# Cross-attention and a routed feed-forward: a changed order of small steps on VectorE and ScalarE, and identity products on TensorE

### What is the reference?

```python
def proj(x, W, bias):
    y = (x @ W.T + bias).reshape(b, s, H, dk, M)
    return jnp.transpose(y, (0, 2, 1, 3, 4))
def interfere(x):
    return x + 0.1 * amp[0] * jnp.einsum('bhsdi,hij->bhsdj', x, interference)
qh, kh, vh = (interfere(proj(...)) for q, k, v)      # q from layernorm(x), k and v from ctx
scores = jnp.einsum('bhqdm,bhkdm->bhqkm', qh, kh) / math.sqrt(dk)
weights = jax.nn.softmax(scores, axis=3)
out = jnp.einsum('bhqkm,bhkdm->bhqdm', weights, vh)
x = x + out.reshape(b, s, dm) @ Wo.T + bo
h = _layernorm(x)
out = h @ W.T + b
probs = softmax(h @ gate_w.T + gate_b); rank = RANKS[argmax(probs)]
x = x + out + (h @ A[:rank].T) @ B[:, :rank].T
```

### What was edited?

Seven edits. In the middle groups o1 and c0 change places in unit 1, and in unit 4 the division comes ahead of h's low parts. In group 0 the layer norm of group 1 is made in two parts: its four small steps after unit 2's maximum, its application after unit 3's. In the last group ScalarE's turn and masks of units 2 and 4 come behind the first fills of the next unit, VectorE takes xt's low part ahead of unit 5's maximum, and unit 7's division, f3, the turn's low part, f2 and the routing stand in a new order. TensorE multiplies the identity with itself, into banks that nothing reads, 6 and 8 times at the start and 8 and 5 times around h1 in the tail.

```diff
--- before.py
+++ after.py
@@ -65,7 +65,7 @@
     EARLY = ("O0", "H0")
 
     SLOTS = ((("o0",), ("v1",), ("c1", "x0"), ("q0",), ("q1",), ("xa",), ("k3", "xt"), ("f2",)),
-             (("v0",), ("c0", "o1"), ("x1", "k0"), ("k1",), ("h0", "h1"), ("k2",), ("f0", "f1"), ("f3",)))
+             (("v0",), ("o1", "c0"), ("x1", "k0"), ("k1",), ("h0", "h1"), ("k2",), ("f0", "f1"), ("f3",)))
     ZERO_SLOTS = ((("Wo0", "v0"), ("v1",), ("c0", "c1"), ("k0",), ("q0",), ("q1",), ("k3",), ("Wf2",)),
                   (("Wo1",), ("Wo2", "Wo3"), ("Wf0",), ("x0", "x1"), ("k1",), ("k2",), ("Wf1",), ("Wf3",)))
     LAST_SLOTS = ((("o0",), ("v1",), ("h0",), ("h1",), (), ("xt", "f0"), ("f1",), ("X0", "f2")),
@@ -639,6 +639,8 @@
                 if parts[-1] == M + 1:
                     last.then_inc(masked, 1)
 
+            TURNED_LATE = (2, 4)
+
             def seeds(it, u):
 
                 g = it.g
@@ -657,6 +659,11 @@
                     seeds(it, u)
                     for name in it.slots[0][u]:
                         do_fill(it, name)
+                    if it is FINAL and u - 1 in TURNED_LATE:
+                        turn_out(g * UG + (u - 1), (u - 2) % 2, (u - 2) // 2)
+                        masks(it, u - 1)
+                    if it is FINAL and u == 2:
+                        seed_rstd(1, g - 1, (1,), 1)
                     if u == 2:
                         masks(it, 1)
                     for name in it.slots[1][u]:
@@ -669,11 +676,13 @@
                                          s_exp[:].rearrange("p a b c n -> p (a b c n)"), ACT.Exp, scale=SCALE)\
                         .then_inc(exp_done, 1)
                     first = isinstance(g, int) and g == 0 and u == 0
+                    if it is FINAL and u in TURNED_LATE:
+                        continue
                     if not first and not last_unit:
                         pu = (u - 1) % UG
                         turn_out(g * UG + u, pu % 2, pu // 2)
-                    if it is FINAL and u in (0, 1):
-                        seed_rstd(1, g - 1, (u,), u)
+                    if it is FINAL and u == 0:
+                        seed_rstd(1, g - 1, (0,))
                     elif it is FINAL and u == 5:
                         seed_rstd(1, g, (0,), 1)
                     if u != 1:
@@ -957,10 +966,6 @@
                 if it is ZERO and u == 0:
                     dve.wait_ge(x_loaded, (g + 2) * 16)
                     ln_stats(0, g + 1, x_sb)
-                elif it is ZERO and u == 2:
-                    ln_rstd(0, g + 1)
-                    dve.wait_ge(fill_done, it.done(it.names[0]))
-                    ln_apply(0, g + 1, x_sb, xn)
                 elif u == 2 and it.post:
                     x1_made(it, "o0", "o1")
                     ln_stats(1, g - 1, x1)
@@ -982,6 +987,12 @@
                     elif u == 6:
                         ln_rstd(1, it.g, (0,), 1)
                         ln_apply(1, it.g, x1, hn, (0,), 1)
+                if it is ZERO:
+                    if u == 2:
+                        ln_rstd(0, it.g + 1)
+                    elif u == 3:
+                        dve.wait_ge(fill_done, it.done(it.names[0]))
+                        ln_apply(0, it.g + 1, x_sb, xn)
                 if it is ZERO or not it.prep:
                     return
                 if u == 0:
@@ -994,19 +1005,21 @@
                 g = it.g
                 for u in range(UG):
 
+                    if it is FINAL and "xt" in it.slots[0][u]:
+                        do_fill(it, "xt")
                     dve.wait_ge(scores_done, g * UG + (u + 1))
                     nc.vector.tensor_reduce(top[:, :, 0:2 * M],
                                             s_max[:].rearrange("p r k m s -> p r (k m) s"), AX.X, ALU.max)\
                         .then_inc(max_done, 1)
                     turned = not (isinstance(g, int) and g == 0 and u < 2)
-                    turn_first = u == 1 or it is FINAL and u == 5
+                    turn_first = u == 1 or it is FINAL and u in (5, 7)
                     if turned and turn_first:
                         turn_lo(g * UG + (u - 1), u % 2, (u - 2) % UG // 2)
                     next_x(it, u)
                     after_shift = [name for name in it.slots[0][u]
                                    if name[0] == "f" or it is ZERO and name == "v0" or it is FINAL and name == "h1"]
                     for name in it.slots[0][u]:
-                        if name not in after_shift:
+                        if name not in after_shift and not (it is FINAL and name == "xt"):
                             do_fill(it, name)
 
                     dve.wait_ge(max_turned, g * UG + (u + 1))
@@ -1022,10 +1035,17 @@
                         ln_apply(1, g - 1, x1, hn, (1,), 1)
                     if it is FINAL and u == LAST_ROUTED:
                         routing(it)
-                    turns_next = any(name in ("x0", "x1", "h0", "h1", "H0") for name in it.slots[1][u])
+                    turns_next = any(name in ("x0", "x1") for name in it.slots[1][u])
                     if turns_next:
                         for name in it.slots[1][u]:
                             do_fill(it, name)
+                    if it is FINAL and u == UG - 1:
+                        out_norm(g * UG + u)
+                        do_fill(it, "f3")
+                        turn_lo(g * UG + u, 0, BG - 1)
+                        do_fill(it, "f2")
+                        routing(it, "X0")
+                        continue
                     for name in after_shift:
                         do_fill(it, name)
                     if turned and not turn_first:
@@ -1040,13 +1060,10 @@
                     if not turns_next:
                         for name in it.slots[1][u]:
                             do_fill(it, name)
-                    if "X0" in it.slots[0][u]:
-                        routing(it, "X0")
                     if urgent:
                         norms(it, u)
 
             run_groups(iteration)
-            turn_lo(NG * UG - 1, 0, BG - 1)
             out_norm(NG * UG)
             turn_lo(NG * UG, 1, BG - 1)
             do_fill(FINAL, "T0")
@@ -1070,11 +1087,18 @@
             mm, tr = nc.tensor.matmul, nc.tensor.transpose
             pe.wait_ge(ident_made, 1)
 
+            def stay_warm(bank, times):
+
+                for _ in range(times):
+                    mm(bank[:, 0:P], ident[:], ident[:], start=True, stop=True)
+
+            stay_warm(attention_bank(2), 6)
             pe.wait_ge(spread_made, 1)
             pe.wait_ge(inter_loaded, 16 * (HB + 1))
             mm(o_ps[:, 0:KC * M], spread, inter_raw[:].rearrange("p k j -> p (k j)"), start=True, stop=True)\
                 .then_inc(inter_spread, 1)
 
+            stay_warm(attention_bank(3), 8)
             pe.wait_ge(mix_made, 1)
 
             def weights(w, name):
@@ -1316,7 +1340,9 @@
             pe.wait_ge(bank_drained[FINAL.bank("T0")], FINAL.drained("T0"))
             for j in range(TT):
                 out_lora(j, attention_bank(j)).then_inc(final_done, 1)
+            stay_warm(turn, 8)
             do_fill(AFTER, "h1")
+            stay_warm(turn, 5)
             do_fill(AFTER, "xa")
             pe.wait_ge(bank_drained[AFTER.bank("h1")], AFTER.drained("h1"))
             out_products(2, attention_bank(2))
```

### Where does the old version spend its time?

One profiled execution on the slowest core, in us unless ns is written; L12 is line 12 of the kernel. 1 busy time (PEld: TensorE's weight loads), 2 busy tenths in 40 slices (PEclk: granted clock), 3 DMA queues, 4 the chain that ended last, 5 costly groups with the idle time before them and its releaser, 6 DMA issues.

```text
span 533.3 us, 16029 instructions
## 1 busy us (share of the span) xinstructions
PE 498.2 (93%) x7018; PEld 435.3 (82%) x7018; DVE 401.9 (75%) x946; ACT 239.4 (45%) x515; POOL 143.3 (27%) x126
## 2 busy tenths in 40 slices
PE   4998699999999999999999999999999999977985
PEld 4986597779987889789987989788987988766865
DVE  4668956987878877986878877886888786886753
ACT  1553554535532664346433663355425563263311
POOL 1168204142121604051231504070323303050010
PEclk9999989999999999999999999999999999998987
DMA  7901200010010200120010200120010001000011
GB/s 241 340 5 41 69 12 3 1 59 25 1 42 2 82 1 2 41 81 2 2 42 4 78 2 2 41 80 3 2 41 3 2 2 42 1 1 2 2 41 39
DMA packets 12636, 19.77 MB, mean 37 GB/s; under 512 B 3540, under 2 KB 3540, under 8 KB 12568
## 3 DMA queue, kind: packets, MB, share of 16 engines
q1 hardware_dynamic: 9344, 12.47, 7.1%
q10 hardware_dynamic: 3224, 6.29, 3.5%
HBM read 14.57 MB, written 4.19 MB: 35 GB/s over the span
## 4 chain that ended last, share of the span: by engine, by line
PE 76%; DVE 13%; ACT 5%; DMA 2%; issue 1%; POOL 1%; DVEq 0%; ACTq 0%; SPq 0%
PE fill L1095 40%; PE s_exp L1300 9%; PE o_ps L1235 6%; PE o_ps L1242 4%; PE s_exp L1297 3%; PE turn L1275 3%; DVE v_blk L804 2%; DVE rden L931 2%; PE s_max L1259 2%; PE fill L1159 2%; ACT hT_xbo L541 2%; ACT actT_hi L542 1%; PE s_max L1088 1%; PE fill L1107 1%; DVE actT_lo L767 1%
## 5 line engine op out<-in xcount | busy, mean ns | idle before, releaser
L668 ACT ACTIVATE prob<-s_exp 128x1024 f32<-128x1024 f32 x64 | 65.9, 1030 | 161.2 <-PE s_exp L1300 161.2
L430 POOL TENSOR_TENSOR k_top<-qk,chan_mask 128x1024 fp32r<-128x1024 f32 x31 | 58.8, 1896 | 172.7 <-ACT qk L548 147.4
L998 DVE TENSOR_REDUCE top<-s_max 128x16 f32<-128x1024 f32 x64 | 77.7, 1214 | 12.7 <-PE s_max L1259 12.3
L1300 PE MATMUL s_exp<-qk_masked 64*128 64x128 f32 x1024 | 72.2, 281 | 0.0
L483 POOL TENSOR_TENSOR x_y<-x_y,bf_row 128x512 f32<-128x512 f32 x16 | 20.5, 1281 | 175.1 <-DVE x_y L881 139.9
L931 DVE RECIPROCAL rden<-o_ps 128x128 f32<-128x128 f32 x64 | 61.1, 954 | 5.0 <-PE o_ps L1242 3.8
L1300 PEld LDWEIGHTS s_exp<-qk_masked 64*128 64x128 f32 x1024 | 63.2, 190 | 0.0
L1013 DVE TENSOR_SCALAR shift<-turn 128x128 bf16<-128x128 f32 x64 | 18.5, 289 | 50.2 <-PE turn L1275 49.9
L619 ACT ACTIVATE qk_masked<-qk,chan_mask 128x256 f32<-128x256 f32 x124 | 55.6, 498 | 0.0
L548 ACT ACTIVATE qk<-fill,bqk 128x256 f32<-128x256 f32 x64 | 28.5, 471 | 46.4 <-PE fill L1095 46.4
L1235 PE MATMUL o_ps<-prob,ones 128*32 128x128 f32 x1024 | 42.1, 283 | 3.7 <-DVE o_sb L933 2.2
(11 more groups left out here) (183 smaller groups left out, 1228.1 us busy)
## 6 DMA issues: line engine op xcount, KB each, us to landing
c_in<-in_ctx_dram SPq DMA_DIRECT2D x7, 512.0 KB, 3.6
x_in<-in_x_dram SPq DMA_DIRECT2D x7, 512.0 KB, 3.5
out_dram<-x_y SPq DMA_DIRECT2D x7, 512.0 KB, 2.8
qk<-in_L_xattn_Wk_dram ACTq DMA_DIRECT2D x1, 1024.0 KB, 6.2
qk_masked<-in_L_xattn_Wq_dram ACTq DMA_DIRECT2D x1, 1024.0 KB, 9.8
v_blk<-in_L_xattn_Wv_dram ACTq DMA_DIRECT2D x1, 1024.0 KB, 13.6
hT_xbo<-in_L_xattn_Wo_dram ACTq DMA_DIRECT2D x1, 1024.0 KB, 16.1
x_y<-in_L_ffn_W_dram ACTq DMA_DIRECT2D x1, 1024.0 KB, 19.7
```

The source lines that it names most:

```text
L430: nc.gpsimd.tensor_tensor(k_top[b % 2][:], k_sb[par][:, :, toks].unsqueeze(2).broadcast_to([P, KC, M, S]), chan_mask[:].unsqueeze(1).unsqu ...
L668: nc.scalar.activation(prob[:].rearrange("p a b c n -> p (a b c n)"), s_exp[:].rearrange("p a b c n -> p (a b c n)"), ACT.Exp, scale=SCALE)\
L998: nc.vector.tensor_reduce(top[:, :, 0:2 * M], s_max[:].rearrange("p r k m s -> p r (k m) s"), AX.X, ALU.max)\
L1300: last = mm(s_exp[:, r, kbl, mp, :], k_chan[b % 2][rows, kb, 2 * mp:2 * mp + 2].rearrange("p m s -> p (m s)"), q_par[b % 2][rows, kb].rear ...
```

### How long did it take before?

| | |
|---|---|
| time, median of 3 runs | 530.79 us (529.85 to 535.62) |
| the profiled execution: its time, its span | 535.08 us, 533.3 us |
| TensorE matmul busy | 498.2 us (93%) |
| VectorE, ScalarE, GpSimd busy | 401.9 us (75%), 239.4 us (45%), 143.3 us (27%) |
| TensorE busy, granted clock, 100 to 470 us | 365.81 of 370 us, 1.00 |
| TensorE busy, granted clock, 40 to 100 us (group 0) | 52.06 of 60 us, 0.94 |
| TensorE busy, granted clock, 470 to 500 us (last group) | 23.67 of 30 us, 0.94 |
| granted clock 512 to 514 us, 522 to 526 us (tail) | 0.50, 0.50 |
| VectorE in group 0, chain of waits from 60.16 us to unit 3's maximum at 64.06 us | four small steps of the norm 1.41, 0.97, 0.18, 0.17 us, apply 1.00 us |

### What happened to the run time?

Change in run time: -2.6%.

The changed kernel takes 518.68 us (median of 4 runs, 518.39 to 519.24) where the kernel before took 532.88 us beside it (4 runs, 529.85 to 535.62): a ratio of 0.9735, 95% interval 0.9688 to 0.9783. The profiled execution took 518.42 us, with a span of 516.5 us; the one of before had 533.3 us. Its own time, 535.08 us, lies at the slow end of the runs before, so the difference of the two traces, 16.8 us, is larger than that of the medians, 14.2 us.

The account below looks back on a forecast made before the run. TensorE, busy 93% of the span, was taken to bound the kernel. Gains of 1 + 2 + 6 + 3 + 2.5 + 2 = 16.5 us, less 2.3 us, gave 516.5 us, 511 to 523 in 8 of 10 cases.

Parts of the forecast that it names:

- allowance of 2.3 us: Whole kernel: 2.3 us taken off the summed gain of 16.5 us for waits that reappear on VectorE.
- the gain lies where TensorE idles: Outside 100 to 470 us, where TensorE is 98.9% busy: removed waits mostly pay twice, through the half-speed stretch that follows.
- Last group, predicted 3 us: Last group: taking xt's high part before a turn and three masks on ScalarE gives 1.8 plus 1.2 us.
- Unit 7, predicted 2.5 us: Last group's unit 7: routing delays o's low part, a 2.00 us wait then half speed; gain 1.5 plus 1.0 us.
- Group 0, predicted 6 us: Group 0: norm split over two units, small steps away from GpSimd's masking, gives 3 us of waiting and 3 of clock.
- Start, predicted 2.0 us: Start: identity products in waits that exist anyway give 2.0 us if they raise the clock before 8.1 us.
- Tail, predicted 2.0 us: Wait before h1: identity products keep the tail warm; routing on VectorE then ends last, so 2.0 of 3.3 us remain.
- Middle groups, predicted a gain of 1 us: Between 100 and 470 us: exchange and division can only remove part of some 4 us idle; 1 us counted.
- way to a slower kernel: Six middle groups: VectorE's order delays shift or maximum about 0.7 us each, half-speed identity products delay weights; 535 us, slower 0.03.

### Why was the prediction right in its total and wrong in some of its terms?

The kernel became 14.2 us faster, 518.68 us against 532.88, because TensorE, which bounds it, no longer stands in three waits of 3.1, 2.58 and 2.00 us for small steps of VectorE and ScalarE, and no longer runs at half speed behind them. (Stretches are measured below by turns: a unit's turn is the product by which TensorE turns its maxima, once in each unit.) All parts but the last were measured by runs, with the kernel before, the kernel before with the step ahead of it in this table, or the changed kernel around them:

| part | by medians |
|---|---|
| group 0's norm over two units | 3.8 us |
| last group: ScalarE's turns and masks later, xt's low part first | 4.3 us |
| unit 7: division, f3 and the turn's low part ahead of f2 and the routing | 3.4 us |
| identity products, start and tail together | 2.5 us |
| division ahead of h's low parts, middle groups | -2.2 us |
| exchange of o1 and c0 (traces only: 0.35 us in each of 5 groups, 0.92 us in group 1) | 2.7 us |

The sum is 14.5 us, and 14.2 were measured. The exchange was not run alone; its number is the time from unit 1's turn to unit 2's, before less after. The sum agrees better than its parts are known: the runs with and without unit 7's new order overlap, and by the traces this order gives 1.8 to 3.1 us.

The prediction was 516.5 us with 511 to 523 around it, from a sum of 16.5 us less 2.3 us for waits that come back on VectorE. The measured 518.68 us lies inside. The forecast gain of 14.2 us is even the measured one, and the 2.2 us between the two times come from the kernel before, whose three recorded runs had a median of 530.79 us where the median beside the changed kernel was 532.88. That the gains agree so closely is luck in part: terms that were too large by some 4 us stand beside terms that were too small by some 2 us and an allowance of 2.3 us that was not tied to any one wait. Point by point:

- That the gain lies where TensorE idles, and not in the middle groups, was right. TensorE waited 3.1 us for one maximum in group 0, 2.58 us for xt's low part and 2.00 us for o's low part; after the change the first and the last are gone and the second is 0.60 us.
- Last group, predicted 3 us for the order around xt: measured 4.3 us. The size was too small. I counted the wait for xt and the clock behind it, but not the shorter waits ahead of it. With this order alone, the stretch from unit 2's turn to unit 4's was already 0.97 us shorter (10.57 us against 11.54). Of this 0.60 us comes where h1's high part no longer stands behind a turn and three masks on ScalarE (TensorE's wait of 0.56 us for it is gone), and 0.37 us where h0's no longer stands behind the norm's logarithm and exponential (a wait of 0.97 us became 0.55).
- Unit 7, predicted 2.5 us: 3.4 us by medians that are only roughly known, since the runs overlap, and 2.7 us by means. The traces give 1.8 us of wait in every execution, and up to 1.3 us more where the clock had fallen behind the wait, which it did in two of four. The forecast of 1.5 us for the wait and 1.0 us for the clock fits that.
- Group 0, predicted 6 us, was too large: the split norm alone gave 3.8 us. The wait, counted as 3 us, was 2.5 us by the turns: 3.06 us went and 0.46 us came back one unit earlier, ahead of c's low part. The 3 us for the clock were read from the one trace, and there the clock fell for longer than in the others. The profiled executions of three kernels with the same code and the same wait took 6.91, 8.46 and 9.51 us for the stretch behind it, with a clock from 1.00 to 0.50. Of the 2.6 us between the extremes an average execution pays a part, which I estimate at 3.8 less 2.5, so 1.3 us.
- Start, predicted 2.0 us: without the identity products the first turn came 1.54 us later (over all traces 1.1 to 2.5 us). That the products would cost nothing and leave TensorE at full speed by 7.7 us was right: 16 weight matmuls took 2.02 us instead of 3.75. TensorE then waits 0.25 us for the next weights to land.
- Tail, predicted 2.0 us for the identity products around h1: 0.84 us. I took the clock loss from one trace, and it was one of the two with the largest. From h1's transposes to the end the trace before took 11.75 us, six traces without the products 10.58 to 11.75, and the two with them 9.78 and 9.88. So the products give 0.7 to 2.0 us there, from execution to execution.
- Middle groups, predicted a gain of 1 us from both edits, with the remark that they can only remove waits. That step was wrong for one of the two. The exchange gives 0.35 us a group and 0.92 us in group 1. c0's four transposes (0.60 us) were too short to cover VectorE's emptying of v1's bank: in group 3 it ended at 227.91 us and the product behind the transposes started at 227.96. o1, twelve products in 2.9 us, goes to another bank than before and c0 to v1's, and the next product follows at once. Of the 0.35 us a group about 0.2 is this wait; the rest lies in gaps of under 0.1 us each and is not explained. The division ahead of h's low parts takes 0.28 us of wait away before the products with v and makes one of 0.65 us before xa, because xa goes into the PSUM bank that h0's transposes leave only when its low part is written. It costs 0.36 us a group, 2.2 us in all: the changed kernel with this part undone takes 516.47 us. In total the two gave 0.5 us. The prediction's way to a slower kernel had a delay of about 0.7 us in each of the six middle groups, of the shift or the maximum; the delay that came has this size and falls on h's low part instead.

The same 256-column matmul takes 0.41 us at a clock of 0.50 and 0.28 us at 1.00. The moment at which the clock rises varied: the first 16 weight matmuls took 3.59 to 3.76 us in the six traces without identity products ahead of them, and the second 16 took 1.95 to 2.79 us. The page on TensorE in the Trainium skill ("TensorE: Matmul & The Clock Gate", Part 1) says that "the default state is throttled, and activity releases the throttle", between 1.2 and 2.4 GHz, and that the moment of the release differs from run to run. The traces agree, by the numbers above. The times follow the clock: ten runs of the kernel before had mean clocks of 0.980 to 0.993 and times of 534.6 to 530.0 us.

Not settled: whether products in group 0's wait would keep the clock in every execution. With the wait kept and 12 identity products in it the time was 530.95 us against 532.89, and the interval of the ratio, 0.9942 to 1.0001, just reaches no difference. Nor was the norm tried with its small steps short but still ahead of the maximum; I estimate that half of the 3.1 us of wait would have stayed, from the steps' times in both traces.

### What carries over to other kernels?

Where one engine is full, look at each of its waits, ask which small step on another engine's program order ends last before it, and place that step by who needs it next: ahead of the work whose consumer comes later. A new order only trades one consumer's wait for another's, so both have to be read; the division ahead of h's low parts took 0.28 us off one and put 0.65 us on the other. Cost a half-speed stretch from several executions, not from the one in the profile, and count on it only in part.

### What did the hardware show?

- An identical stretch of program with an identical wait of 3.1 us ran on at a clock of 1.00, 0.71 then 0.60, or 0.50 in three executions, and took 6.91, 8.46 and 9.51 us. The spread of a kernel's times went with its clock: 530.04 to 534.58 us in ten runs of the kernel before, at mean clocks of 0.993 to 0.980, and 518.39 to 519.24 us after, where all four runs had 0.999 or 1.00.
- The same wait of 2.00 us in the tail was followed by a clock of 1.00 in two traces and by one that fell to 0.50 in two others. From the last unit's turn to h1, the four transposes at 521.55 us in the trace before, it took 15.57 us in the first two and 16.49 and 16.87 us in the others.
- Twelve identity products filled a wait of 3.1 us in the kernel before without moving its end: the turn behind it started at 64.14 us, 8.82 us after the one of the unit before, where it had been 8.81 us.
- On VectorE a step of the norm on 2 columns took 1.41 us on the chain before (1.48 us in its line below, which starts 0.09 us earlier) while GpSimd was masking a k tile, beside 0.17 us for its like a moment later. In the changed kernel, with GpSimd idle, the same step took 0.15 us. And applying the norm took 1.80 us there instead of 1.00 us when GpSimd's work then fell beside it. That GpSimd is the reason was not tried. The lines of VectorE, the first two from before and the last two from after:

```profile
60.07 1.48 DVE L712 TENSOR_TENSOR half_vr<-rstd 128x2 f32<-128x2 f32 x1
63.06 1.00 DVE L723 TENSOR_SCALAR xn<-x_in,mv,rstd 128x512 f32<-128x512 f32 x2
53.58 0.15 DVE L721 TENSOR_TENSOR half_vr<-rstd 128x2 f32<-128x2 f32 x1
59.62 1.80 DVE L732 TENSOR_SCALAR xn<-x_in,mv,rstd 128x512 f32<-128x512 f32 x2
```
